# One block for all stages, and the sum of the last stage on TensorE, x1 first

### What does this kernel compute?

```python
def reference(x, Wq, Wk, Wv, Wa, ba, Wo, gamma, beta, Wr, W1, W2, W3):
    x = layernorm(x + attention(x))          # attention adds its own residual: 2x + out @ Wo
    # experts, on x1 = the line above
    probs = softmax(x1 @ Wr.T); idx = top_k(probs, 2)
    w = probs[idx] / probs[idx].sum()
    hmid = silu(x1 @ W1[e]) * (x1 @ W3[e])
    ffn = sum over the two chosen e of w_e * (hmid @ W2[e])
    return layernorm(x1 + ffn)
```

### What does the change do?

All stages share one block; the waits that the ends of the blocks gave are now waits on semaphores. The flag is computed on VectorE in the last step of the attention, its product comes ahead of the total on TensorE, and its copy behind `row_slots`. In the last stage TensorE sums in PSUM: for each block of rows a product of the identity with x1, then one with each contribution. All eight products of x1 come first. Statistics and normalisation read PSUM.

```diff
@@
-        with nc.Block() as block, ExitStack() as c1:
+        block = ctx.enter_context(nc.Block())
+
+        with ExitStack() as c1:
@@ TensorE, end of the attention stage
                 rank_rows(pe, NG - 1, pR)
+                nc.tensor.matmul(pO[0][0:1, 0:1], flag_f[:, 0:1], ones_col[:], start=True, stop=True).then_inc(s_flag_sum, 1)
                 add_up_tally(pe, pSS[:, 0, :], 0)
-                pe.wait_ge(s_fl, 3)
-                nc.tensor.matmul(pO[0][0:1, 0:1], flag_f[:, 0:1], ones_col[:], start=True, stop=True).then_inc(s_flag_sum, 1)
@@ VectorE, in the last step of the attention
+                    if not more:
+                        flag()
@@ VectorE, end of the attention stage (flag() holds the three operations taken away here)
                 row_slots(dve, last, pR)
+                dve.wait_ge(s_flag_sum, 1)
+                nc.vector.tensor_copy(flag_i[0:1, :], pO[0][0:1, 0:1]).then_inc(s_flag, 1)
                 row_slots_f(dve, last)
                 row_slots_i(dve, last)
                 empty_and_table(dve, pSS[:, 0, :], 0)
-                dve.wait_ge(rng_done, B)
-                nc.vector.tensor_tensor(rng_sb[:], rng_sb[:], rng_sb[:], ALU.mult).then_inc(s_fl, 1)
...
-        with nc.Block() as block, ExitStack() as c3:
+        with ExitStack() as c3:
@@ SyncE and TensorE, under the branch that is skipped
+                    sp.wait_ge(s_sent, 16 * TOPK * NTILES * 2)
+                    sp.wait_ge(m_table, TABLE * 2)
...
+                    pe.wait_ge(m_table, TABLE * 2)
@@
-        with nc.Block() as block, ExitStack() as c5:
+        with ExitStack() as c5:
@@
-        with nc.Block() as block, ExitStack() as c6:
+        with ExitStack() as c6:
@@ last stage
+            total = [c6.enter_context(nc.psum_tensor(f"total{n}", [P, TB * D], F32)) for n in range(NBLK)]
...
             @block.sync
             def _(sp):
+                for r in range(4):
+                    sp.wait_ge(t_made[r], 32 * (NSLOT // 4))
...
-            @block.gpsimd
-            def _(pool):
+            @block.tensor
+            def _(pe):
+                for n in (7, 0, 1, 2, 3, 4, 5, 6):
+                    if n == 5:
+                        pe.wait_ge(t_y, 2 * (NSLOT - 1))
+                    if n == 6:
+                        pe.wait_ge(t_y, 2 * NSLOT)
+                    nc.tensor.matmul(total[n][:], ident[:], y_sb[:, of_block(n), LOG:WIDE], start=True, stop=False)
                 for n in range(NBLK):
-                    pool.wait_ge(f_load[n], 16 * TOPK)
-                    nc.gpsimd.tensor_tensor(made[:, 0, of_block(n), :], made[:, 0, of_block(n), :],
-                                            made[:, 1, of_block(n), :], ALU.add).then_inc(f_made, 1)
+                    pe.wait_ge(f_load[n], 16 * TOPK)
+                    for k in range(TOPK):
+                        mm = nc.tensor.matmul(total[n][:], ident[:], made[:, k, of_block(n), :].rearrange("p n d -> p (n d)"),
+                                              start=False, stop=k == TOPK - 1)
+                    mm.then_inc(f_x, 1)
@@ ScalarE
-                        nc.scalar.activation(fo[:, n % 4, t, :], made[:, 0, i, :], ACT.Identity,
+                        nc.scalar.activation(fo[:, n % 4, t, :], total[n][:, t * D:(t + 1) * D], ACT.Identity,
                                              scale=frs[:, i:i + 1], bias=fshift[:, i:i + 1]).then_inc(f_fo, 1)
@@ VectorE
-                    dve.wait_ge(f_made, n + 1)
-                    nc.vector.tensor_tensor(made[:, 0, blk, :], made[:, 0, blk, :], y_sb[:, blk, LOG:WIDE],
-                                            ALU.add).then_inc(f_x, 1)
                     dve.wait_ge(f_x, n + 1)
-                    for t in range(n * TB, (n + 1) * TB):
-                        nc.vector.bn_stats(fst[:, t, :], made[:, 0, t, :]).then_inc(f_bn, 1)
+                    for t in range(TB):
+                        nc.vector.bn_stats(fst[:, n * TB + t, :], total[n][:, t * D:(t + 1) * D]).then_inc(f_bn, 1)
```

More of the change, by code:

```diff
@@ L1075, in residual, with flag @@
                                                    2.0, pY, ALU.mult, ALU.add).then_inc(y_done, 1)
+                def flag():
+                    dve.wait_ge(rng_done, B)
+                    nc.vector.tensor_tensor(rng_sb[:], rng_sb[:], rng_sb[:], ALU.mult).then_inc(s_fl, 1)
+                    dve.wait_ge(s_fl, 1)
+                    nc.vector.tensor_scalar(rng_sb[:], rng_sb[:], DECAY_LIMIT ** 2, None, ALU.is_lt).then_inc(s_fl, 1)
+                    dve.wait_ge(s_fl, 2)
+                    nc.vector.tensor_reduce(flag_f[:, 0:1], rng_sb[:].rearrange("p b g e -> p (b g e)"), AXIS.X,
+                                            ALU.min).then_inc(s_fl, 1)
                 def row_stats(b):
@@ L1597, in build @@
             f_load = [sem(f"f_load{n}") for n in range(NBLK)]
-            f_made, f_x, f_bn, f_join = sem("f_made"), sem("f_x"), sem("f_bn"), sem("f_join")
+            f_x, f_bn, f_join = sem("f_x"), sem("f_bn"), sem("f_join")
+            total = [c6.enter_context(nc.psum_tensor(f"total{n}", [P, TB * D], F32)) for n in range(NBLK)]
             f_rs, f_shift, f_fo = sem("f_rs"), sem("f_shift"), sem("f_fo")
```

### What did one profiled run look like?

How to read it: one execution, slowest core, us unless ns; L and a number is a source line. 1 busy time by engine, 2 the same in 40 slices (tenths; PEclk the granted TensorE clock), 3 DMA queues, 4 the chain that set the end, 5 groups by cost and what they waited for, 6 DMA issues and landing times. The chain is left out here.

```text
span 607.4 us, 12126 instructions
## 1 busy us (share of the span) xinstructions
PE 486.5 (80%) x3968; PEld 430.4 (71%) x3969; DVE 371.8 (61%) x947; ACT 258.4 (43%) x585; POOL 216.2 (36%) x242
## 2 busy tenths in 40 slices
PE   1568999999999999999971029999999999998000
PEld 0558777787778888887751029999999999998000
DVE  5554676777777787787748106555554655555085
ACT  3354555555566656657521013333333233332037
POOL 5427980000003700173747102344442444333160
PEclk9977899999999999999985559999999999999655
DMA  9901660000000100010112285788887788882293
GB/s 285 364 2 75 238 231 13 2 2 1 1 2 15 51 10 2 7 50 20 41 37 90 52 302 164 268 277 271 266 263 248 268 264 264 269 275 77 64 256 104
DMA packets 49770, 83.33 MB, mean 137 GB/s; under 512 B 5392, under 2 KB 34576, under 8 KB 44592
## 3 DMA queue, kind: packets, MB, share of 16 engines
q1 hardware_dynamic: 43152, 69.99, 35.2%
q0 software_dynamic: 4656, 9.75, 4.6%
q10 hardware_dynamic: 1904, 2.89, 1.4%
HBM read 61.29 MB, written 21.31 MB: 136 GB/s over the span
## 5 line engine op out<-in xcount | busy, mean ns | idle before, releaser
L451 POOL DMA_INDIRECT expert_rows<-y_sb,slot_i x64 | 69.8, 1091 | 178.1 <-ACT y_sb L426 159.6
L1580 POOL DMA_INDIRECT made_rows<-yt,to_i x80 | 77.3, 966 | 149.2 <-DVE yt L1554 134.0
L1536 DVE TENSOR_TENSOR hT<-pU,sg 128x512 f32<-128x512 f32 x80 | 55.2, 691 | 73.0 <-PE pU L1456 69.5
L1506 ACT ACTIVATE sg<-pG 128x512 f32<-128x512 f32 x80 | 47.9, 598 | 121.9 <-PE pG L1456 91.3
L1473 PE MATMUL pD<-w_sb,hT 128*128 x640 | 78.2, 275 | 2.9 <-DVE hT L1536 2.9
L1473 PEld LDWEIGHTS pD<-w_sb,hT 128*128 128x128 f32 x640 | 74.6, 192 | 3.3 <-issue 3.3
L1066 DVE TENSOR_TENSOR am<-pAT,causal 128x768 f32<-128x768 f32 x64 | 60.7, 949 | 19.5 <-PE pAT L647 19.4
L667 PE MATMUL pO<-am,vs 128*64 128x256 f32 (+1 forms) x512 | 56.4, 342 | 2.3 <-DVE am L1066 2.3
L1454 PE MATMUL pG<-x_hi,wt 128*128 128x256 f32 x160 | 48.8, 305 | 0.0
L646 PE MATMUL pAT<-qd,kd 64*128 64x256 f32 x256 | 45.7, 431 | 2.9 <-DVE am L1066 1.8
L1456 PE MATMUL pU<-x_hi,wt 128*128 128x256 f32 x160 | 45.5, 285 | 0.0
(11 more groups left out here) (234 smaller groups left out, 1215.9 us busy)
## 6 DMA issues: line engine op xcount, KB each, us to landing
wt<-expert_parts SPq DMA_DIRECT2D x40, 1024.0 KB
xt<-expert_rows SPq DMA_DIRECT2D x40, 133.0 KB
expert_parts<-high SPq DMA_DIRECT2D x16, 256.0 KB, 2.6
expert_parts<-w_lo SPq DMA_DIRECT2D x16, 256.0 KB, 2.4
made<-made_rows SPq DMA_DIRECT2D x16, 256.0 KB, 5.3
x_sb<-in_L_attn_x SPq DMA_DIRECT2D x4, 512.0 KB, 8.2
w_lo<-in_L_ffn_W ACTq DMA_DIRECT2D x1, 2048.0 KB, 14.5
w_lo<-in_L_ffn_W SPq DMA_DIRECT2D x1, 2048.0 KB, 12.4
```

The source lines that it names most:

```text
L451: nc.gpsimd.indirect_dma_start(out=rows_d[:, :], out_offset=bass.IndirectOffsetOnAxis(ap=slot_i[:, k, t:t + 1], axis=0), in_=y_sb[:, t, LO ...
L1506: nc.scalar.activation(sg[:, a], pG[a][:], ACT.Silu).then_inc(t_silu, 1)
L1536: nc.vector.tensor_tensor(hT[:, r % 2, 2 * a:2 * a + 2, :], pU[a][:], sg[:, a], ALU.mult).then_inc(t_hid, 1)
L1580: nc.gpsimd.indirect_dma_start(out=made_d[:, :], out_offset=bass.IndirectOffsetOnAxis(ap=to_i[:, r, n:n + 1], axis=0), in_=yt[:, r, n, :], ...
```

### What were the times without the change?

| what | value |
| --- | --- |
| time, median of 3 (lowest to highest) | 608.31 us (607.51 to 609.6) |
| the profiled execution | 609.49 us, span 607.4 us |
| busy: TensorE, VectorE, ScalarE, GpSimd | 80%, 61%, 43%, 36% |
| granted TensorE clock, 315 to 320 us | 0.50 |
| granted TensorE clock, 340 to 360 us; DMA 340 to 345 us | 0.50; 1 GB/s |
| granted TensorE clock, 365 to 370 us | 1.00 |
| granted TensorE clock, 555 to 565, 565 to 570, 570 to 607 us | 1.00, 0.56, 0.50 |

### What happened to the run time?

Change in run time: -3.8%.

The changed kernel took 586.51 us (585.13 to 587.8, four runs) against 608.44 us (607.51 to 609.6) of the kernel before beside it: a ratio of 0.9615 with an interval of 0.958 to 0.965. The profiled execution took 587.8 us, its span is 586.0 us.

A forecast was written before the change was run, and what follows sets the result against it. Two mostly waiting stretches, routing to experts and the way into the last stage, were taken as the bound. 12 + 5.5 + 6.5 = 24 us off 608.3 gave 584 us, range 577 to 592.

The forecast's parts named there:

- Step 1: Routing to experts: SyncE needs only flag and branch, so the first weight load moves from 351.44 to near 339.5; 12 us go.
- Step 2: Experts to last stage: a direct wait for the landing (2.5 us) starts made-row loads near 567.3, not 572.84; 5.5 us.
- Step 3: Last stage: VectorE without its addition and GpSimd beside it; quicker blocks and a sooner pipeline start, together 6 to 7 us.
- a better pace: Last stage: loads (1.9 us a block) or ScalarE (about 2.2) pace it, some 18 us for eight blocks instead of 20.
- an earlier start: Last stage: the pipeline starts sooner behind its first load; no size of its own, within the 6 to 7 us.
- Step 4: Last stage: TensorE must keep up; a pair of 512-column products takes 1.9 us at full clock, no more than its load.
- the clock hold or come back soon: TensorE entering the last stage: x1 products fill 561 to 568.5, so full clock should hold or return soon.

### Why the forecast of 584 us came out near 586.5, and which steps missed

**The main cause.** Some three quarters of the gain come from the ends of blocks that are gone, with what goes on there: all engines leave one block before any starts in the next. In the two traces the path from the last row scatter to the first expert product fell from 22.5 to 13.0 us, and from the last scatter of made rows to their first load from 9.35 to 2.33 us. With one block for all stages, the early flag and the old last stage the kernel took 590.78 us, a ratio of 0.9692; with four blocks and the new last stage it took 606.2 us, a ratio of 0.9948. With nothing but the end ahead of the last stage put back the changed kernel took 593.59 us, and with nothing but the two ends between routing and experts put back 596.01, where it took 586.51 with neither. The rest of the gain, 6.3 us, is the last stage, 34.6 us before and 28.3 after.

Most of the wait at an end is not a transfer under way. In the kernel before, the last scatter of made rows starts at 563.49 us, the last bytes move before 566, and then no engine and no DMA engine works up to 572 us (stretch, length, busy time of TensorE and of its weight loads, VectorE, ScalarE and GpSimd, granted clock, DMA share, GB/s):

```profile
565.00:566.00 1.00, 0.00 (x0) 0.00 (x0) 0.00 (x0) 0.00 (x0) 0.00 (x0) 0.79 0.20 66
566.00:567.00 1.00, 0.00 (x0) 0.00 (x0) 0.00 (x0) 0.00 (x0) 0.00 (x0) 0.50 0.00 0
...
571.00:572.00 1.00, 0.00 (x0) 0.00 (x0) 0.00 (x0) 0.00 (x0) 0.00 (x0) 0.50 0.00 0
```

The forecast added 12, 5.5 and 6.5 us to 24. The traces gave 9.5, 7.0 and 6.3, less 1.4 us by which the attention and the expert stage were longer: 21.4 us of span. The total is near since two sizes missed in opposite directions.

**Step 1: 12 us between routing and experts, since SyncE goes straight to the weights. Right for the weights, too large for the path.** The weights started at 339.42 us, forecast 339.5. What followed was mis-sized: the forecast let the first expert product come as long behind the weights as before (351.44 to 359.53, 8.1 us), but it came 11.4 us behind (339.42 to 350.81). The weights no longer start with all rows landed; the rows' landing, 7.6 us behind the start of the last scatter in that trace, now ends later than anything else. So this step gave 9.5 us and not 12 in the profiled pair. It is not the same in each execution: with the old sum in one block the landing took 5.2 us and the whole path 11.5, with the products of x1 moved 4.2 and 10.5, and in that trace the step gave the 12 us.

Why the landing varies stays open. With the first 2 MB of weights held until the scatters had landed it took 3.55 us, less than the 4.2 to 7.6 us beside the weights, but that is one trace. The Trainium skill, "DMA: Bandwidth & Descriptors", section "Queues, rings and completion order", says that the increment of a semaphore lands only after all earlier writes from that DMA engine, across its queues; the longer landings beside the weight loads agree, though no run here shows the mechanism itself. Holding the weights gained nothing: 587.91 us, the first product 12.5 us behind the last scatter.

**Step 2: 5.5 us between experts and last stage. Right in mechanism, a little small.** It gave 7.0. The term that was off is the landing: it was put at 2.5 us behind the end of the last scatter's issue, and 1.36 us behind it (556.34 to 557.70) the loads had already started. With this one end of a block put back into the changed kernel, 9.50 us passed again from the last scatter to the first load, and the time rose to 593.59 us.

**Step 3: 6 to 7 us in the last stage, through a better pace and an earlier start. The sum was right, both terms were wrong, and that is luck.** Scaling on ScalarE ran for 20.1 us before (584.58 to 604.65) and 13.8 us after (569.47 to 583.26), while the forecast had 18: its pace was 1.8 us a block and not 2.2. Its four instructions take 1.49 us, reading PSUM, where they took 1.63 from SBUF, and it no longer waits for VectorE. The earlier start didn't come: scaling began 11.7 us behind the first load before, and 11.8 after. The two misses cancel.

The timeline before splits the gain in pace. While GpSimd was adding, two blocks of scaling started 3.5 and 3.8 us behind the one ahead; behind its last addition (591.2 us) they came every 2.4 us, with VectorE's own addition of 0.68 us still in each; in the changed kernel they come every 1.8 us. By these rows some 2.5 us of the 6.3 go with GpSimd and most of the rest with the addition; no run took the two apart. While GpSimd added, three of VectorE's operations on four columns took 1.23 to 1.25 us; without it they took 0.15 to 0.17. The Trainium skill, "SBUF — State Buffer", section "Who interferes with whom", says that some VectorE instructions and GpSimd take a shared pair of ports as an exclusive lock for a whole instruction; the three stalls of about the length of one GpSimd addition (1.26 us) in the trace agree.

**Step 4: TensorE keeps up. Right, and it hangs on the order.** Two products of 512 columns took 1.72 us in steady state, less than ScalarE's 1.8. The eight products of x1 took 7.07 us (552.68 to 559.75) and fell wholly into the time in which the last made rows were still computed, scattered and loaded. With each x1 product moved beside its block the kernel took 591.32 us: TensorE then needs 2.58 us a block and the last stage 34.8 us, which is what the old additions needed (34.6). Behind the end of a block, where the x1 products can't start early (four blocks, new sum), the stage took 31.5 us. So the sum on TensorE is worth 6.3 us in one block with x1 first, 3.1 in four blocks, and nothing with x1 beside its block. The two parts of the change aren't independent.

The forecast had the clock hold or come back soon. It held in part. The same kind of rows for the changed kernel:

```profile
560.00:561.00 1.00, 0.00 (x0) 0.00 (x0) 0.00 (x0) 0.00 (x0) 0.00 (x0) 1.00 1.00 292
...
562.00:563.00 1.00, 1.00 (x3) 0.44 (x3) 0.00 (x0) 0.00 (x0) 0.00 (x0) 1.00 1.06 310
563.00:564.00 1.00, 1.00 (x2) 0.00 (x0) 0.00 (x0) 0.00 (x0) 0.00 (x0) 0.53 1.16 334
...
565.00:566.00 1.00, 1.00 (x3) 0.35 (x2) 0.90 (x8) 0.00 (x0) 0.00 (x0) 0.50 1.16 293
566.00:567.00 1.00, 1.00 (x3) 0.52 (x2) 0.04 (x1) 0.50 (x2) 0.00 (x0) 0.76 1.10 286
567.00:568.00 1.00, 1.00 (x4) 0.43 (x3) 0.71 (x4) 0.00 (x0) 0.00 (x0) 1.00 1.14 297
```

TensorE had no work for 2.0 us before 561.76, then worked for 1.3 us at 1.00, and from 563 us some 3.4 us were granted at 1.2 GHz. Why is not shown: with the weights held back, and with the first two ends put back, it had as good as the same pause (1.9 us), and the clock stayed at 1.00. The dip cost part of the earlier start. Scaling began 11.8 us behind the first load with it, and 10.8 and 10.4 without; the whole stage took 28.3 us, and 28.1 and 27.4.

**What stays open.** With the first two ends of blocks in place but the flag computed early, 12.2 and 12.4 us passed from the last row scatter to the first weights, and 14.4 before. The early flag is the one edit left on that path, but no run had it alone. What the engines do in the idle time at an end of a block wasn't taken apart either.

### What carries over to other kernels?

Where the profile shows every engine and the DMA engines idle between two stages, measure the distance from the last transfer's issue to the next stage's first one: here the end of a block ahead of the last stage cost 7 us, and waits on just the semaphores that the next stage needs gave it back. Work that doesn't depend on the transfer in flight belongs into that gap, ahead of the wait in the engine's order: with the products of x1 ahead of the wait the sum on TensorE was worth 6.3 us, and with them behind it nothing. And when a wait goes away, ask which one was hidden behind it; here it was the landing of the scattered rows.

### What was not expected of the hardware?

- The last row scatter's landing isn't a constant: 4.2, 5.2 and 7.6 us in three traces with the same instructions at that place. The path from its start to the first expert product took 10.5 to 13.0 us in the four traces with these instructions, and 12.5 with the weights held back.
- The path from the last scatter of made rows to their first load took 2.33 us in all five traces without an end of a block there, and 9.35 to 9.50 us in the three with one.
- The attention stage differs between executions by more than some changes are worth: the last row scatter started at 333.80 to 340.98 us in eight traces, although the code ahead of it is nearly the same. So kernels are compared here stretch by stretch and not only by their spans.
